# Attention with a schedule of sixteen slots: each large product of the middle steps in a pair of slots of its own

## The diff under test

The slots of V, O, residual, statistics, y1 and its transposes become part of the kind of step. The first step keeps V in slot 9, and the last its slots. In the middle steps O goes from slots 5 and 7 to 5 and 9, the first V product from 9 to 13, the residuals to 6 and 10, the statistics to 7 and 11, y1 to 13 and 14, y1's first transposes to 15 and the second to slot 3 of the step after. The sums over w_chunk move from slots 8, 10, 13 to 2, 9, 15 and the splitting of x into halves from (9, 11), (12, 14) to (5, 9), (8, 12). o_hi and o_lo get five buffers instead of four, since a block of the next batch is written before the second O product has read all of this one.

```diff
-O_SLOTS, RESID_SLOTS, STATS_SLOTS, Y1_SLOTS, YT_SLOTS = (5, 7), (6, 8), (7, 9), (11, 12), (13, 15)
-V_FIRST, V_SECOND = 9, 1
-SUM_SLOTS = (8, 10, 13)
-X_HI_SLOTS, X_LO_SLOTS = (9, 11), (12, 14)
+V_SECOND, YT_LATE = 1, 3
+SUM_SLOTS = (2, 9, 15)
+X_HI_SLOTS, X_LO_SLOTS = (5, 9), (8, 12)
...
-    dict(project=p, attend=a, close=c) for p, a, c in
-    ((True, True, False), (True, True, True), (False, True, True)))
+    dict(project=p, close=c, v_first=v, o=o, resid=r, stats=st, y1=y, yT=yt) for p, c, v, o, r, st, y, yt in
+    ((True, False, 9, (), (), (), (), ()),
+     (True, True, 13, (5, 9), (6, 10), (7, 11), (13, 14), (15,)),
+     (False, True, None, (5, 7), (6, 8), (7, 9), (11, 12), (13, 15))))
 COPIES = 3
+O_BUFS = NBLK + 1
+
+
+def o_at(q, blk):
+
+    return (q * NBLK + blk) % O_BUFS
...
-        o_hi = sb("o_hi", [P, NBLK, S], F16)
-        o_lo = sb("o_lo", [P, NBLK, S], F16)
+        o_hi = sb("o_hi", [P, O_BUFS, S], F16)
+        o_lo = sb("o_lo", [P, O_BUFS, S], F16)
...
+            def y1_transposes(q, k):
+                for c in range(2):
+                    for s in range(SB):
+                        ins = pe.matmul(ps_g[:, c * S + s * P:c * S + s * P + P],
+                                        y1[:, q % 2, s, (2 * k + c) * P:(2 * k + c + 1) * P], ident[:],
+                                        start=True, stop=True, is_transpose=True, skip_group_check=True)
+                ins.then_inc(yT_done, 1)
...
-                    if now["project"] and slot == V_FIRST:
+                    if slot == now["v_first"]:
                         if now["close"]:
                             pe.wait_ge(resid_done, (m + 1) * SB)
-                        elif now["attend"]:
+                        else:
                             pe.wait_ge(v_ready, (b + 1) * SB)
                         v_product(1 - par, 0)
-                    if now["attend"] and slot == V_SECOND:
+                    if slot == V_SECOND:
                         if now["close"]:
-                            wait(pe, yT_ready, m * 2)
+                            wait(pe, yT_ready, (m - 1) * 2 + 1)
                             pe.wait_ge(ctx_scale_ready, 1)
                         pe.wait_ge(v_ready, b * SB + 1)
                         v_product(par, 1)
-                    if now["close"] and slot in O_SLOTS:
-                        s = O_SLOTS.index(slot)
+                    if slot == YT_LATE and m >= 1:
+                        pe.wait_ge(v_ready, (b + 1) * SB)
+                        y1_transposes(m - 1, 1)
+                    if slot in now["o"]:
+                        s = now["o"].index(slot)
                         if s == 1:
                             pe.wait_ge(resid_done, m * SB + 1)
-                        elif now["attend"]:
+                        else:
                             pe.wait_ge(v_ready, (b + 1) * SB)
-                        else:
-                            pe.wait_ge(yT_ready, m * 2)
+                            wait(pe, yT_ready, m * 2)
                         for c in range(KC):
                             if s == 0:
                                 pe.wait_ge(o_lo_ready, m * NBLK + c + 1)
                             for k, (o, w) in enumerate(((o_hi, w_hi), (o_lo, w_hi), (o_hi, w_lo))):
-                                ins = pe.matmul(ps_g[:], o[:, c, s * P:s * P + P], w4(w, 5)[:, c, :],
+                                ins = pe.matmul(ps_g[:], o[:, o_at(m, c), s * P:s * P + P], w4(w, 5)[:, c, :],
                                                 start=(c == 0 and k == 0), stop=(c == KC - 1 and k == 2))
                         ins.then_inc(proj_done, 1)
-                    if now["close"] and slot in YT_SLOTS:
-                        k = YT_SLOTS.index(slot)
+                    if slot in now["yT"]:
+                        k = now["yT"].index(slot)
                         pe.wait_ge(y1_ready, (m + 1) * SB)
                         if k == 1:
                             pe.wait_ge(yT_ready, m * 2 + 1)
@@ -430,12 +445,7 @@
                             pe.wait_ge(v_ready, n * SB + 1)
                         else:
                             pe.wait_ge(resid_done, (m + 1) * SB)
-                        for c in range(2):
-                            for s in range(SB):
-                                ins = pe.matmul(ps_g[:, c * S + s * P:c * S + s * P + P],
-                                                y1[:, 1 - par, s, (2 * k + c) * P:(2 * k + c + 1) * P], ident[:],
-                                                start=True, stop=True, is_transpose=True, skip_group_check=True)
-                        ins.then_inc(yT_done, 1)
+                        y1_transposes(m, k)
...
+            def y1T_copy(q, k):
+                act.wait_ge(yT_done, q * 2 + k + 1)
+                act.wait_ge(ctx_scale_ready, 1)
+                second = q % 2
+                pair = t["y1T"][:, q - second:q - second + 2, :].rearrange("p q (c r s) -> p (q c) r s", c=KC // 2, r=2)
+                act.activation(pair[:, 2 * k:2 * k + 2, second, :], ps_g[:].rearrange("p (c s) -> p c s", c=2),
+                               ACT.Copy, scale=t["ctx_scal"][:, 0:1]).then_inc(yT_ready, 1)
...
-                        act.copy(o_hi[:, blk, :], o_whole[:]).then_inc(o_hi_ready, 1)
-                    if now["project"] and slot == V_FIRST:
+                        act.copy(o_hi[:, o_at(q, blk), :], o_whole[:]).then_inc(o_hi_ready, 1)
...
+                    if slot in now["yT"]:
+                        k = now["yT"].index(slot)
+                        y1T_copy(m, k)
+                    if slot == YT_LATE and m >= 1:
+                        y1T_copy(m - 1, 1)
...
-                    if now["close"] and slot == STATS_SLOTS[-1]:
+                        pool.tensor_tensor(o_lo[:, o_at(q, blk), :], o_whole[:], o_hi[:, o_at(q, blk), :], ALU.subtract).then_inc(o_lo_ready, 1)
+                    if now["close"] and slot == now["stats"][-1]:
...
-                    if now["close"] and slot in STATS_SLOTS:
-                        s = STATS_SLOTS.index(slot)
+                    if slot in now["stats"]:
+                        s = now["stats"].index(slot)
                         dve.wait_ge(resid_done, m * SB + s + 1)
                         dve.bn_stats(stats[:, s, :], resid[:, s, :]).then_inc(stats_done, 1)
-                    if now["close"] and slot in RESID_SLOTS:
-                        s = RESID_SLOTS.index(slot)
+                    if slot in now["resid"]:
+                        s = now["resid"].index(slot)
...
-                    if now["close"] and slot in Y1_SLOTS:
-                        s = Y1_SLOTS.index(slot)
+                    if slot in now["y1"]:
+                        s = now["y1"].index(slot)
```

More of the change, by code:

```diff
@@ L264, in lagging @@
             if slot >= lag:
-                return (b, slot - lag, par) if now["attend"] else None
+                return b, slot - lag, par
             return (b - 1, slot - lag + H, 1 - par) if now["close"] else None
@@ L315, in step @@
                         first_loads()
-                    if now["attend"] and blk == 2:
+                    if blk == 2:
                         wait_alone(sp, resid_done, b * SB, passed)
@@ L374, in step @@
                 for slot in range(H):
[L375 to L381, removed]
-                            for s in range(SB):
-                                ins = pe.matmul(ps_s[:, 2 * (slot % 2) + w, s, :], stack[:, blk, j, 0, w, s * P:s * P + P],
-                                                stack[:, blk, j, 1, w, :], start=True, stop=True)
-                        ins.then_inc(scores_done, 1)
+                    blk, j = slot // PER_BLK, slot % PER_BLK
+                    if j == 0:
+                        pe.wait_ge(stacked[blk], stack_count(b))
+                    wait(pe, exp_done, b * H + slot - 1)
+                    for w in range(2):
+                        for s in range(SB):
+                            ins = pe.matmul(ps_s[:, 2 * (slot % 2) + w, s, :], stack[:, blk, j, 0, w, s * P:s * P + P],
+                                            stack[:, blk, j, 1, w, :], start=True, stop=True)
+                    ins.then_inc(scores_done, 1)
                     if now["project"] and slot % 2 == 0:
@@ L493, in project @@
                     for k, (o, w) in enumerate(((o_hi, w_hi), (o_lo, w_hi), (o_hi, w_lo))):
-                        ins = pe.matmul(out, o[:, c, s * P:s * P + P], w4(w, 5)[:, c, :], start=(c == 0 and k == 0), stop=(c == KC - 1 and k == 2))
+                        ins = pe.matmul(out, o[:, o_at(m, c), s * P:s * P + P], w4(w, 5)[:, c, :], start=(c == 0 and k == 0), stop=(c == KC - 1 and k == 2))
                     if c == KC - 1:
@@ L569, in step @@
                         act.wait_ge(t["w_lo_ready"], 6)
[L570 to L578, removed]
+                    act.wait_ge(bias_ready, b * H + slot + 1)
+                    wait(act, mix_done, b * H + slot - 3)
```

(22 more changed lines are left out.)

## What the kernel has to compute

```python
# x (8, 256, 512); 16 heads of 32; D = 512; the four score weights are scaled up, lambda is drawn per head
def _L0_attn_ref(x, q1_w, k1_w, q2_w, k2_w, v_w, o_w, lambda_param):
    q1 = _heads(x @ q1_w.T, B, S); k1 = _heads(x @ k1_w.T, B, S)
    q2 = _heads(x @ q2_w.T, B, S); k2 = _heads(x @ k2_w.T, B, S)
    v = _heads(x @ v_w.T, B, S)
    attn1 = softmax(einsum('bhqd,bhkd->bhqk', q1, k1) / scale)
    attn2 = softmax(einsum('bhqd,bhkd->bhqk', q2, k2) / scale)
    out = einsum('bhqk,bhkd->bhqd', attn1 - lam * attn2, v)
    return out.transpose(0, 2, 1, 3).reshape(B, S, D_MODEL) @ o_w.T

y1 = _layernorm(x + attn(x))                  # the part that the change touches
y2 = _layernorm(y1 + xattn(y1, fside, ctx))   # gated causal convolution with 32 filters of length 512
out = _layernorm(y2 + ffn(y2))                # ternary weights: each quantised by the mean of |w|
```

## Where the time went without the edit

| | us |
|---|---|
| median of 3 runs | 1081.09 (1077.63 to 1081.28) |
| the profiled execution | 1078.76 |
| its span | 1077.0 |
| TensorE busy in the span | 944.0 (88%) |
| VectorE busy | 793.0 (74%) |
| ScalarE busy | 596.0 (55%) |
| six middle steps (124 to 466 us), granted clock | 1.00 |
| in the 57 us from 240 to 297: TensorE, VectorE, ScalarE busy | 52.49 (92%), 51.03 (90%), 48.02 (84%) |

### Its profile

One profiled execution on the slowest core, in us unless ns is written; L12 is line 12 of the kernel. 1 busy time (PEld: TensorE's weight loads), 2 busy tenths in 40 slices (PEclk: granted clock), 3 DMA queues, 4 the chain that ended last, 5 costly groups with the idle time before them and its releaser, 6 DMA issues. The chain is left out here.

```text
span 1077.0 us, 20382 instructions
## 1 busy us (share of the span) xinstructions
PE 944.0 (88%) x7237; PEld 653.4 (61%) x7237; DVE 793.0 (74%) x1454; ACT 596.0 (55%) x1677; POOL 440.2 (41%) x802
## 2 busy tenths in 40 slices
PE   0777898989999998976758899999999999999995
PEld 0646676767776777653434566666666666666673
DVE  7888889898989898997665567657576665757554
ACT  0546878888888888887547764322332332333121
POOL 0001123232323232323147845847567484746420
PEclk9988999999999999998779999999999999999998
DMA  9689566666766656573049764435544543454000
GB/s 360 193 180 167 99 121 126 118 128 119 138 120 126 131 110 135 107 147 95 20 152 247 215 178 119 115 97 128 136 119 114 127 128 85 119 144 113 21 10 30
DMA packets 70869, 138.34 MB, mean 128 GB/s; under 512 B 5008, under 2 KB 41936, under 8 KB 65392
## 3 DMA queue, kind: packets, MB, share of 16 engines
q1 hardware_dynamic: 70768, 137.04, 54.3%
HBM read 103.38 MB, written 16.86 MB: 112 GB/s over the span
## 5 line engine op out<-in xcount | busy, mean ns | idle before, releaser
L575 ACT ACTIVATE probs<-ps_s,neg_bias 128x256 f32<-128x256 f32 x512 | 235.6, 473 | 73.6 <-DVE neg_bias L787 72.8
L1176 PE MATMUL ps_c<-w_qkv,prod_hi 128*128 128x512 f16 (+3 forms) x1024 | 216.7, 302 | 14.2 <-DVE gated L1390 7.8
L1325 POOL TENSOR_TENSOR prod_lo<-prod,prod_hi 128x1024 f16<-128x1024 f32 x64 | 140.0, 2192 | 147.0 <-ACT prod_hi L1259 120.8
L779 DVE TENSOR_REDUCE row_max<-ps_s 128x4 f32<-128x1024 f32 x128 | 156.2, 1220 | 48.8 <-PE ps_s L383 48.1
L394 PE MATMUL ps_p<-x_halves,w_qkv 128*128 128x256 f16 x1344 | 160.8, 277 | 11.4 <-DVE qk L793 11.4
L1219 PE MATMUL ps_h<-y_hi,w_qkv 128*128 128x256 f16 x704 | 158.4, 273 | 0.0
L1219 PE MATMUL ps_h<-y_lo,w_qkv 128*128 128x256 f16 x704 | 158.4, 273 | 0.0
L394 PEld LDWEIGHTS ps_p<-x_halves,w_qkv 128*128 128x128 f16 x1344 | 132.9, 99 | 31.6 <-DVE qk L793 13.9
L1176 PE MATMUL ps_c<-w_qkv,prod_lo 128*128 128x512 f16 (+3 forms) x512 | 148.0, 302 | 0.0
L1176 PEld LDWEIGHTS ps_c<-w_qkv,prod_hi 128*128 128x128 f16 x1024 | 99.4, 99 | 77.7 <-issue 13.4
L1427 DVE SCALAR_TENSOR_TENSOR g<-h,ffn_scal,ps_h 128x256 f32<-128x256 f32 x88 | 41.9, 477 | 133.2 <-ACT h L1290 133.2
(11 more groups left out here) (203 smaller groups left out, 1681.8 us busy)
## 6 DMA issues: line engine op xcount, KB each, us to landing
stack<-qk SPq DMA_DIRECT2D x84, 256.0 KB, 5.9
x_halves<-in_ctx_gate SPq DMA_DIRECT2D x16, 1024.0 KB, 9.2
xT<-in_ctx_gate SPq DMA_DIRECT2D x16, 1024.0 KB, 7.1
w_chunk<-in_wffn SPq DMA_DIRECT2D x8, 1056.0 KB, 10.4
toeplitz<-filt_halves_dram SPq DMA_DIRECT2D x8, 1024.0 KB
w_qkv<-toeplitz SPq DMA_DIRECT2D x32, 256.0 KB, 4.6
late_pieces<-in_wpieces SPq DMA_DIRECT2D x7, 768.0 KB, 5.8
stack<-in_xT SPq DMA_DIRECT2D x4, 1024.0 KB, 9.2
```

The lines of the kernel that those rows point to most:

```text
L575: ins = act.activation(probs[:, slot % 4, w, s, :], ps_s[:, 2 * (slot % 2) + w, s, :], ACT.Exp, bias=neg_bias[:, slot % 2, w, s:s + 1], sc ...
L779: dve.tensor_reduce(row_max[:, hp], ps_s[:, 2 * hp:2 * hp + 2], AX, ALU.max).then_inc(max_done, 1)
L1176: ins = pe.matmul(ps_c[:, n % 2, mb * P:D], x[:, h % 2, cols].rearrange("p g i j -> p (g i j)"), toep[:, h % TOEP_SLOTS, half, 0:D - mb * ...
L1325: pool.tensor_tensor(prod_lo[:, h % 2, at], prod[:, h % 2, at], prod_hi[:, h % 2, at], ALU.subtract).then_inc(lo_ready, 1)
```

## Timing with the edit

The kernel now needs 0.81% more time.

The changed kernel takes 1089.24 us, the median of 6 runs (1086.15 to 1091.28), against 1081.18 us for the kernel before in the same comparison (6 runs, 1077.08 to 1082.51). The ratio is 1.0081, with a 95% interval of 1.006 to 1.0103: slower by 8.1 us. The profiled execution took 1086.15 us, its span 1084.4 us, 7.4 us more than before.

A forecast was written before the change was run, and what follows sets the result against it. TensorE and VectorE were taken to share the bound. The terms, 6 x (3.2 - 2.5) + 3 = 7 us, less about 1 hidden by other waits, made it 6 us slower, 1087 us, in a range of 1070 to 1098.

The forecast's parts named there:

- The bound: In a middle step TensorE (92% busy) and VectorE (90%) share the bound; a large product's slot costs TensorE about 3.5 us.
- The gain: Middle steps: evener odd slots give 1.9 us in slots 6 and 7, 0.6 in 12 to 15, together 2.5 a step.
- The stall: Slot 2: VectorE stands 3 to 5.5 us for the w_chunk load, a loss of 3.2 us a middle step.
- the y1 store: SyncE's queue: y1 finishes in slot 14, its store takes 5.1 us to land and delays the load by up to 2.5.
- the load's landing: Before slot 2's sum: w_chunk, issued at 303.41 us, takes 8.9 us to land, a stall of 2.6 us.
- the q/k low halves: Slot 3: VectorE's stall makes them late, so TensorE's products of slot 4 wait, with 1 to 2 us of slack.
- The first step: Its load stands in the same place as in the middle steps, so it loses 3 us.
- a deduction of 1: Whole kernel: about 1 us of the 7 us sum is hidden by other waits.

## Afterwards

### Why the prediction was right

The main cause of the slowdown is shown: the first sum over the feed-forward weights' chunk, moved from slot 8 to slot 2, makes VectorE stand for a load that is issued only when the step begins. It waits 17.8 us in six middle steps (2.97 each, 2.1 to 3.9) and 3.75 us in the first. With that sum alone put in slot 4, the changed kernel has no such wait and took 1065.65 us against 1077.13 for the kernel before (0.9885); with the sums alone moved in the kernel before, it took 1098.2 us (1.0201).

- **The bound.** The prediction said that TensorE and VectorE share the bound and that slots with one large product cost 3.5 us. With the sum in slot 4, seven of the eight pairs of slots took 6.4 to 7.0 us. Three of the four pairs with two large products took 6.96 to 6.97; the fourth, slots 4 and 5, took 7.49.
- **The gain.** It said 2.5 us a step outside the stall. Slots 6 and 7 went from 8.33 to 6.36 us (1.9 predicted, 1.97 measured). Slots 12 to 15 gave 0.13 us instead of 0.6: slots 14 and 15 take 6.91 us and not 6.4. They hold y1's transposes besides PV, and PV still waits 0.62 us for ScalarE's copy; slots 6 and 7 take 6.36 us with a like wait (0.55) and no transposes. All slots but 2 to 5 together gave 13.6 us in six steps, 2.26 each. Slots 2 to 5 took 0.25 us more than before even without the stall (13.80 against 13.55 us, with the sum in slot 4), so a middle step as a whole gained 2.0 us.
- **The stall.** It put VectorE's wait at 3 to 5.5 us and the loss for TensorE at 3.2 us a step, with 1 to 2 us of slack for the products of slot 4. The wait was 2.97 on average. Slots 2 to 5 went from 13.55 to 16.46 us (mean of six steps), a loss of 2.91, of which 2.65 goes with the stall (13.80 with the sum in slot 4).
- **The term that was mis-sized** is the y1 store, said to push the load back by up to 2.5 us because SyncE waits for it to land. In the step read the store took 2.8 us to land and not the 5.1 of before, and the wait for it ended 0.4 us after the low halves were ready; over the six middle steps SyncE waited 3.7 us for it, 0.6 each. With that wait moved behind the load's issue the middle steps were 0.4 us shorter each and the kernel took 1085.52 us (1.0075, against 1.0081 for the change). Against this, the load's landing was put too short: 8.9 us was the shortest of the six middle steps before (8.9 to 11.0, 10.0 on average), and it took 10.2 on average after the change. VectorE came to slot 2 some 7.2 us after the issue on average (6.3 in the step read of before), which leaves the 2.97.
- **Routes that were left out.** The prediction let only the q/k low halves carry the stall to TensorE. The slack on that route was 1.23 to 1.24 us in each of the six steps, so it carried 1.7 us of the 2.97 (10.4 us in six steps). Slots 2 and 3 took 1.9 us more than with the sum in slot 4, but slots 4 and 5 another 0.75. There the O product waits for the last low half of the output (3.3 us in the six middle steps, against 1.8 with the sum in slot 4), and in the two steps with the longest stalls TensorE's granted clock fell to 0.50, at 206.5 and 380.6 us, and slots 4 and 5 took 8.65 us, against 8.07 to 8.08 in three of the other four.
- **The first step.** Predicted 3 us, measured 4.3 (62.0 to 66.3 us). Here too two terms are in it: with the sum in slot 4 the step took 59.8 us, so the stall goes with 6.5 us and the rest of the change gave 2.2, which the prediction put at nothing. VectorE's wait of 3.75 us does not account for the 6.5 alone. The mean granted clock of the step was 0.86, against 0.93 with the sum in slot 4; how much of the rest is the clock's is not shown.

The sum then is 6 x (2.91 - 2.26) + 4.3 = 8.2 us, against 7 predicted before a deduction of 1, and 8.1 measured. The forecast of 1087 us, in a range of 1070 to 1098, came close to 1089.24 partly by luck, because errors cancel: gain and loss were each too large by 0.2 to 0.3 us a step, the loss of 3.2 us was close although only 1.7 us came by the route that the prediction named, and the first step's gain and loss were both left small.

SyncE's queue in the changed kernel shows why the load is late: its issue at 308.06 us stands behind copies that wait for VectorE's low halves of slot 15 and go out at 305.43. The Trainium skill, page "DMA: Bandwidth & Descriptors", section "Anatomy of one DMA", says that DMA engines do not wait on semaphores; the wait is done by the issuing sequencer before dispatch. The trace agrees with it: nothing behind the copies in SyncE's program was issued before 307.48. The Trainium skill's same page, section "Rules for kernel authors", advises to issue a DMA early, compute, and wait on its semaphore late. The runs agree: with the sum two slots (about 6.4 us) later, VectorE has no wait for the load at all.

### What to carry to other kernels

When work is moved between the slots of a software pipeline to even out the engines, check for each consumer of a load that its new slot lies behind the load's issue by more than the landing time: here slot 2 came some 7 us after the issue, and the load took 8.9 to 11.0 in the middle steps of the two kernels. The issue time was set here by what stands ahead of it in the queue, not by when its buffer comes free: the last sum over the old chunk ended at 306.58 us, and xT, ahead of the load, went out at 307.48. And a wait of an in-order engine delays everything behind it, so a reduction that nobody needs for many steps can hold up the one that the next product waits for.

The good part of a change can hide behind one such wait: the same slots were 1.2% faster than before with the sum two slots later. Which slots are free also depends on the rest: the sums in their old slots, good before, took 1074.61 us against 1065.65 in the new arrangement, 5.5 us of it, in the six middle steps, a wait for y1, between whose halves one of them had come to stand. And a stall can cost more than the wait: in two of the six middle steps TensorE's granted clock fell as well.

### What had not been expected of the hardware

In the run with the sum in slot 4, TensorE's clock fell in the last step. Granted clock by stretch (the column PEclk), and the scores of slots 3 and 4:

```profile
core 0: us, PE busy (x) PEld busy (x) DVE busy (x) ACT busy (x) POOL busy (x), PEclk, DMA share, GB/s
456.00:464.00 8.00, 5.94 (x41) 3.70 (x40) 8.00 (x19) 7.67 (x28) 3.09 (x8) 1.00 0.87 111
464.00:466.00 2.00, 1.01 (x10) 0.73 (x7) 1.62 (x11) 2.00 (x9) 0.23 (x2) 0.89 1.00 308
466.00:472.00 6.00, 5.69 (x33) 3.71 (x34) 3.55 (x9) 3.55 (x12) 0.78 (x3) 0.50 0.94 233
472.00:480.00 8.00, 5.18 (x30) 2.83 (x28) 6.49 (x15) 6.37 (x24) 2.77 (x7) 0.98 0.92 231
```

```profile
463.97 0.60 PE L396 MATMUL ps_s<-stack 96*128 96x256 f16 x4
...
469.51 1.06 PE L396 MATMUL ps_s<-stack 96*128 96x256 f16 x4
```

From 466 to 472 us the granted clock is 0.50, the lower of the two levels, 1.2 GHz, and four score matmuls take 1.06 us instead of 0.60. Ahead of it lay two waits for ScalarE's copies (1.41 us before 463.51, 1.29 us before 466.31), in a step without q/k products; TensorE was busy 6.95 us of the 10 from 456. In the trace of the kernel before the clock stays at 1.00 at that place, though TensorE was busy no more (6.38 us of the 10 from 471), and so it does in the changed kernel's. Slot 3 took 4.67 us in the one and 2.71 to 2.73 in the five other traces, which is most of the last step's 1.9 us. It was not alone: in the changed kernel with all sums in their slots of before, the clock fell at 488.1 us, in slot 7 of the last step, right after a wait of 1.58 us for a residual; that slot took 6.87 us instead of 5.18 or 5.19. In the middle steps of the changed kernel it fell after TensorE's waits of 2.32 and 2.63 us. With the y1 store's wait moved it fell in two of three steps in which VectorE had waited the same 3.16 us, and not in the third. No run was made to find out what tips it. The Trainium skill, page "TensorE: Matmul & The Clock Gate", section "What's actually happening", says that the gate has these two states and that the lower is the one of an idle array; the level agrees, but the array here was far from idle, and the longer of the two waits ahead was 1.41 us.

The landing time of one and the same y1 store, 512 KB, was 5.1 us before and 2.8 us after the change, at another place in the step; the prediction had carried it over. The load of w_chunk, 1056 KB, took from 8.9 to 11.0 us to land in the six middle steps of one execution of the kernel before.
